# Routed rows in two float16 parts, loaded by transposing DMAs, with the weights stationary in the first expert products

### What is the reference?

```python
# x: 8 x 512 tokens of 256 features
xn = _layernorm(x, axis=-1)
scores = jax.nn.sigmoid(xn @ router_w)
_, top_idx = jax.lax.top_k(scores + expert_bias, 2)
top_scores = jnp.take_along_axis(scores, top_idx, axis=-1)
gates = jnp.sum(jax.nn.one_hot(top_idx, 16) * top_scores[..., None], axis=-2)
def body(acc, ws):           # one of 16 experts; w1, w2: 256 x 256, w3: 256 x 256
    w1, w2, w3, g = ws
    return (acc + ((silu(xf @ w1) * (xf @ w2)) @ w3) * g[:, None], None)
routed, _ = jax.lax.scan(body, jnp.zeros_like(xf), (routed_w1, routed_w2, routed_w3, gf))
x = x + attention(xn) + shared_feed_forward(xn) + routed
```

### Which lines change?

The layer norm's rows are kept as float16 high (by ScalarE) and low (by GpSimd) side by side, 1,024 bytes a row as before, and scattered like that. A transposing DMA loads 256 rows at once as 512 features by 256 rows, into one of four buffers cut from the attention weights' space. In the first products the weights are now stationary, in blocks of 128 hidden features, and 128 rows move; the result has hidden features on the partitions, so neither the rows nor the hidden values are transposed on TensorE. The loops on TensorE and on the DMA-issuing engine unroll four pairs, and the second products run one pair behind the first. Core of the diff:

```diff
-        xs_dram = nc.dram_tensor("rows_by_slot", (NT * P, D), F32, kind="Internal").ap()
+        xs_dram = nc.dram_tensor("rows_by_slot", (NT * P, 2 * D), F16, kind="Internal").ap()
...
+        xn = xn_area.bitcast(F16).rearrange("p (t d) -> p t d", t=NTOK)
...
-        r_x = [[wcut(D, F16) for _ in range(2)] for _ in range(2)]
+        r_x = [wa[i // 2].rearrange("p i k d -> p (i k d)")[:, (i % 2) * 4 * 2 * P:(i % 2 + 1) * 4 * 2 * P]
+               .rearrange("p (c t) -> p c t", c=2 * KD) for i in range(4)]
...
-            def load_rows(r, par):
-                sp.dma_start(xs[par], xs_pairs[r] if isinstance(r, int) else
-                             xs_pairs[bass.ds(r, 1)].rearrange("a p t d -> p (a t) d")).then_inc(s[f"xs_in{par}"], 16)
+            def load_rows(r, q):
+                rows = xs_dram[r * 2 * P:(r + 1) * 2 * P] if isinstance(r, int) else xs_dram[bass.ds(r * (2 * P), 2 * P)]
+                sp.dma_start_transpose(r_x[q], rows).then_inc(s[f"xs_in{q}"], 16)
...
+            def routed(r, q):
+                sp.wait_ge(s["ab_full"], 2 * r - 6)
+                load_rows(r, q)
+                store_rows(r + (-LAG), q % 2)
...
             def keep_rows(n, par):
-                pool.wait_ge(s["xn_made"], n + 1)
+                pool.wait_ge(s["xn_split"], n + 1)
...
-                nc.gpsimd.tensor_copy(dst, xnr[par]).then_inc(s["xn_kept"], 1)
+                nc.gpsimd.tensor_tensor(dst[:, :, D:], xnr[par], dst[:, :, 0:D], ALU.subtract).then_inc(s["xn_kept"], 1)
...
+            def rows_high(n, par):
+                act.wait_ge(s["xn_made"], n + 1)
+                dst = xn[:, n * TB:(n + 1) * TB, :] if isinstance(n, int) else xn[:, bass.ds(n * TB, TB), :]
+                ev.activation(dst[:, :, 0:D], xnr[par], ACT.Identity).then_inc(s["xn_split"], 1)
...
             def h_high(r, par):
-                act.wait_ge(s["rh_full"], r + 1)
-                ev.activation(r_hh[0][par], ps[:, 4 + par, :], ACT.Identity).then_inc(s["rh_high"], 1)
+                act.wait_ge(s["r_h_done"], 2 * r + 2)
+                ev.activation(r_hh[0][par], r_h[par], ACT.Identity).then_inc(s["rh_high"], 1)
...
-                v.tensor_tensor(r_hh[1][par], ps[:, 4 + par, :], r_hh[0][par], ALU.subtract).then_inc(s["rh_low"], 1)
+                v.tensor_tensor(r_hh[1][par], r_h[par], r_hh[0][par], ALU.subtract).then_inc(s["rh_low"], 1)
...
-            def gate_up(r, par, free=True, experts=None):
+            def gate_up(r, q, free=True, experts=None):
+                par = q % 2
...
-                pe.wait_ge(s["rx_low"], r + 1)
+                pe.wait_ge(s[f"xs_in{q}"], (r + (-q)) * 4 + 16)
+                if free:
+                    pe.wait_ge(s["r_h_done"], 2 * r - 2)
...
-                    for n, (x, w) in enumerate(((0, 0), (0, 1), (1, 0))):
-                        for k in range(KD):
-                            at_ = (2 * j + k) * P
-                            i = mm(ps[:, j, :], r_x[x][par][:, at_:at_ + P], weights_at(e, w * EXPERT + k * 2 * RH, 2 * RH),
-                                   start=(n == 0 and k == 0), stop=(n == 2 and k == KD - 1))
+                    for c in range(2 * RH // P):
+                        for n, (x, w) in enumerate(((0, 0), (0, 1), (1, 0))):
+                            for k in range(KD):
+                                i = mm(ps[:, 4 * par + j, c * P:(c + 1) * P],
+                                       weights_at(e, w * EXPERT + k * 2 * RH + c * P, P), r_x[q][:, KD * x + k, j * P:(j + 1) * P],
+                                       start=(n == 0 and k == 0), stop=(n == 2 and k == KD - 1))
...
+            def routed(r, q):
+                up_experts, down_experts = experts_of(r), experts_of(r + (-1))
+                gate_up(r, q, experts=up_experts)
+                routed_down(r + (-1), 1 - q % 2, experts=down_experts)
+
+            quads(pe, routed, 4, NR)
```

More of the change, by code:

```diff
@@ L129, in moe_layer @@
         x_rows = a["L0_attn_hidden_states"].rearrange("b (t p) d -> b p t d", p=P)
-        xs_pairs = xs_dram.rearrange("(r t p) d -> r p t d", p=P, t=2)
         ys_pairs = ys_dram.rearrange("(r t p) d -> r p t d", p=P, t=2)
@@ L191, in moe_layer @@
         assert at[0] <= (NE + 1) * EXPERT - NTOK * D, at[0]
-        xn = arena[:, (NE + 1) * EXPERT - NTOK * D:].rearrange("p (t d) -> p t d", t=NTOK)
+        xn_area = arena[:, (NE + 1) * EXPERT - NTOK * D:]
+        xn = xn_area.bitcast(F16).rearrange("p (t d) -> p t d", t=NTOK)
         group_of = {e: ((e + 2) * EXPERT - ((NE + 1) * EXPERT - NTOK * D) - 1) // D // (NTOK // GROUPS) for e in range(E_EARLY, NE)}
@@ L202, in moe_layer @@
         w12_raw = work[:, 2080:2080 + 2 * KD * SH].rearrange("p (i k h) -> p i k h", i=2, k=KD)
-        w3_raw = xn[:, NTOK - SC:, :]
+        w3_raw = xn_area.rearrange("p (t d) -> p t d", t=NTOK)[:, NTOK - SC:, :]
         wat = [0]
@@ L215, in moe_layer @@
         assert wat[0] <= 2080 + 2 * KD * SH
-        xs = [wcut(2 * D).rearrange("p (t d) -> p t d", t=2) for _ in range(2)]
-        assert wat[0] <= 2080 + 2 * KD * SH, wat[0]
-        wat[0] = 0
-        r_x = [[wcut(D, F16) for _ in range(2)] for _ in range(2)]
+        wat[0] = 2 * L
+        r_x = [wa[i // 2].rearrange("p i k d -> p (i k d)")[:, (i % 2) * 4 * 2 * P:(i % 2 + 1) * 4 * 2 * P]
+               .rearrange("p (c t) -> p c t", c=2 * KD) for i in range(4)]
         r_silu = [wcut(RH) for _ in range(2)]
@@ L280, in moe_layer @@
             "raw_in_early a_full silu_done h_done hh_high hh_low y_full y_in0 y_in1 y_done y2_stored0 y2_stored1 "
-            "xs_in0 xs_in1 rx_full rx_high rx_low ab_full r_silu_done r_h_done rh_full rh_high rh_low "
+            "xs_in0 xs_in1 xs_in2 xs_in3 xn_split ab_full r_silu_done r_h_done rh_high rh_low "
             "ry_full ry_done ys_stored0 ys_stored1 "
@@ L298, in pairs, with quads @@
                     body(i * 2 + (first + j), (first + j) % 2)
+        def quads(eng, body, first, last):
+            with eng.Fori(0, (last - first) // 4) as i:
+                for j in range(4):
+                    body(i * 4 + (first + j), (first + j) % 4)
         @block.sync
@@ L313, in _ @@
             sp.dma_start(xs_dram.rearrange("(p a) d -> p a d", p=P),
-                         zero[:, :].unsqueeze(1).to_broadcast([P, NT, D])).then_inc(s["xs_zeroed"], 16)
+                         zero[:, :].bitcast(F16).unsqueeze(1).to_broadcast([P, NT, 2 * D])).then_inc(s["xs_zeroed"], 16)
             def attention(n, par, load=True):
@@ L329, in _, with shared @@
                 attention(n, n % 2, load=n + 2 < B)
-            def shared(b0, b1, before_last=None):
+            def shared(b0, b1):
                 def load(b, par):
@@ L343, in shared @@
                         load(b + 1, 1 - par)
-                    if before_last and b == b1 - 1:
-                        before_last()
                     if b < B_FIRST:
@@ L382, in store_rows @@
                              ys_pairs[bass.ds(r, 1)].rearrange("a p t d -> p (a t) d"), ys[par]).then_inc(s[f"ys_stored{par}"], 16)
[L384 to L403, removed]
+            for r in range(4):
+                load_rows(r, r)
+            shared(3, B_FIRST)
+            LAG = 6
+            def routed(r, q):
+                sp.wait_ge(s["ab_full"], 2 * r - 6)
+                load_rows(r, q)
+                store_rows(r + (-LAG), q % 2)
+            for r in range(4, 8):
+                sp.wait_ge(s["ab_full"], 2 * r - 6)
+                load_rows(r, r % 4)
+                if r >= LAG:
+                    store_rows(r - LAG, r % 2)
+            quads(sp, routed, 8, NR)
             for r in range(NR - LAG, NR):
@@ L572, in turn @@
                 if nxt:
+                    rows_high(n + 1, 1 - par)
                     x_high(n + 1)
@@ L584, in turn @@
                     ev.activation(gs[0:NH, :], G[0:NH, :], ACT.Exp, bias=gmx[:, :], accum_out=gsum[:, :]).then_inc(s["g_exp"], 1)
+            rows_high(0, 0)
             x_high(0)
@@ L642, in _ @@
                                   scale=scl[:, 10:11]).then_inc(s["routed_high"], 1)
-            def x_high(r, par):
-                act.wait_ge(s["rx_full"], r + 1)
-                ev.activation(r_x[0][par], ps[:, 2 + par, :], ACT.Identity).then_inc(s["rx_high"], 1)
             def gated(r, par):
@@ L651, in gated @@
                     act.wait_ge(s["ab_full"], 2 * r + j + 1)
-                    ev.activation(r_silu[j], ps[:, j, 0:RH], ACT.Silu, scale=inv[:, 8:9]).then_inc(s["r_silu_done"], 1)
+                    ev.activation(r_silu[j], ps[:, 4 * par + j, 0:RH], ACT.Silu, scale=inv[:, 8:9]).then_inc(s["r_silu_done"], 1)
             def h_high(r, par):
-                act.wait_ge(s["rh_full"], r + 1)
-                ev.activation(r_hh[0][par], ps[:, 4 + par, :], ACT.Identity).then_inc(s["rh_high"], 1)
+                act.wait_ge(s["r_h_done"], 2 * r + 2)
+                ev.activation(r_hh[0][par], r_h[par], ACT.Identity).then_inc(s["rh_high"], 1)
```

(67 more changed lines are left out.)

### Where does the old version spend its time?

One profiled execution on the slowest core, in us unless ns is written; L12 is line 12 of the kernel. 1 busy time (PEld: TensorE's weight loads), 2 busy tenths in 40 slices (PEclk: granted clock), 3 DMA queues, 4 the chain that ended last, 5 costly groups with the idle time before them and its releaser, 6 DMA issues.

```text
span 801.0 us, 15781 instructions
## 1 busy us (share of the span) xinstructions
PE 657.0 (82%) x5756; PEld 431.5 (54%) x5757; DVE 533.9 (67%) x989; ACT 300.3 (37%) x503; POOL 201.9 (25%) x175
## 2 busy tenths in 40 slices
PE   0674849769769778899996999899999999998870
PEld 0444546556556554565553555566666666654430
DVE  4788678788788748866885888744545444435664
ACT  1231233313213232333331667555555555532220
POOL 1231222132132010177770000000000000057774
PEclk9987879898898899999998999999999999999996
DMA  8880101011010016358455100233333333246474
GB/s 283 279 274 1 53 2 54 3 52 54 0 52 27 2 53 208 124 178 276 169 172 164 54 27 1 79 106 105 114 111 116 105 105 113 74 146 204 148 248 119
DMA packets 78205, 89.17 MB, mean 111 GB/s; under 512 B 5576, under 2 KB 73552, under 8 KB 78160
## 3 DMA queue, kind: packets, MB, share of 16 engines
q1 hardware_dynamic: 71264, 71.33, 27.6%
q0 software_dynamic: 6176, 16.79, 6.3%
q10 hardware_dynamic: 720, 0.41, 0.2%
HBM read 47.61 MB, written 40.90 MB: 110 GB/s over the span
## 4 chain that ended last, share of the span: by engine, by line
PE 36%; DVE 27%; POOL 18%; issue 11%; ACT 3%; DMA 2%; ACTq 0%; SPq 0%; DVEq 0%; POOLq 0%
PE ps L1453 13%; POOL arena L512 8%; POOL rows_by_slot L501 8%; PE ps L1475 7%; DVE global_q L764 3%; DVE arena L1083 3%; PE ps L1228 2%; DVE softmax_max L811 2%; PE ps L1255 2%; DVE softmax_sum L845 2%; PE ps L1462 2%; PE ps L1431 2%; DVE work L919 2%; ACT arena L637 2%; PE ps L1290 2%
## 5 line engine op out<-in xcount | busy, mean ns | idle before, releaser
L512 POOL DMA_INDIRECT arena<-routed_by_slot,slots x64 | 65.4, 1021 | 287.4 <-DMA routed_by_slot<-work 268.2
L1453 PE MATMUL ps<-arena,work 128*128 x480 | 110.1, 379 | 0.8 <-DVE work L1107 0.8
L1372 PE MATMUL ps<-shared_w_high,work 128*128 128x256 f16 x512 | 79.8, 280 | 27.8 <-ACT work L618 13.9
L618 ACT ACTIVATE work<-work 128x512 f16<-128x512 f32 x64 | 40.3, 630 | 124.8 <-DVE work L919 124.8
L1358 PE MATMUL ps<-xn_T_high,shared_w_high 128*128 128x512 f16 x256 | 78.7, 390 | 3.5 <-DVE slots L992 2.7
L1358 PE MATMUL ps<-xn_T_high,shared_w_low 128*128 128x512 f16 x256 | 78.7, 390 | 0.0
L1372 PEld LDWEIGHTS ps<-shared_w_high,work 128*128 128x128 f16 x512 | 48.5, 100 | 55.0 <-ACT work L618 19.2
L1358 PE MATMUL ps<-xn_T_low,shared_w_high 128*128 128x512 f16 x256 | 77.6, 385 | 0.0
L501 POOL DMA_INDIRECT rows_by_slot<-arena,slots x64 | 63.9, 999 | 51.9 <-DVE slots L992 32.7
L1453 PEld LDWEIGHTS ps<-arena,work 128*128 128x128 f16 x480 | 47.0, 98 | 48.8 <-issue 1.2
L1112 DVE SCALAR_TENSOR_TENSOR work<-ps,w_derived,work 128x256 f32<-128x256 f32 x80 | 38.7, 484 | 46.3 <-ACT work L652 46.3
(11 more groups left out here) (199 smaller groups left out, 1237.8 us busy)
## 6 DMA issues: line engine op xcount, KB each, us to landing
arena<-in_L_ffn_routed_w_dram SPq DMA_DIRECT2D x48, 256.0 KB, 4.8
rows_by_slot<-zeros SPq DMA_DIRECT2D x1, 10240.0 KB, 34.7
work<-rows_by_slot SPq DMA_DIRECT2D x40, 256.0 KB, 2.7
routed_by_slot<-work SPq DMA_DIRECT2D x40, 256.0 KB, 2.2
arena<-_attn_hidden_states_dram SPq DMA_DIRECT2D x8, 512.0 KB, 4.4
x_plus_attention<-arena SPq DMA_DIRECT2D x8, 512.0 KB, 3.2
work<-x_plus_attention SPq DMA_DIRECT2D x8, 512.0 KB, 6.5
plus_shared<-work SPq DMA_DIRECT2D x6, 512.0 KB, 3.2
```

What stands on the lines that cost most here:

```text
L512: pool.indirect_dma_start(out=picked[:, k, t, :], out_offset=None, in_=ys_dram, in_offset=bass.IndirectOffsetOnAxis(ap=slots[:, k, t:t + 1 ...
L618: ev.activation(s_hh[0][q], s_h[q], ACT.Identity).then_inc(s["hh_high"], 1)
L1372: i = mm(ps[:, 4 + 2 * par + t // 2, (t % 2) * D:(t % 2 + 1) * D], s_hh[x][q][:, t * P:(t + 1) * P], w3[w][:, c, :], start=(c == 0 and j = ...
L1453: i = mm(ps[:, j, :], r_x[x][par][:, at_:at_ + P], weights_at(e, w * EXPERT + k * 2 * RH, 2 * RH), start=(n == 0 and k == 0), stop=(n == 2 ...
```

### How long did it take before?

| What | Value |
|---|---|
| Median of three runs | 800.9 us |
| Span of the profiled execution | 801.0 us |
| TensorE busy | 657.0 us (82%) |
| TensorE weight loads | 431.5 us (54%) |
| VectorE busy | 533.9 us (67%) |
| ScalarE busy | 300.3 us (37%) |
| GpSimd busy | 201.9 us (25%) |
| First products (L1453) in the chain that ended last | 13% |
| Second products (L1475) in that chain | 7% |

### What happened to the run time?

Slower: a run takes 10.1% more time than it did.

The changed kernel takes 881.95 us (median of four runs, 880.93 to 882.89) against 800.69 us before (799.58 to 803.12). The ratio is 1.101, with a 95% interval of 1.099 to 1.104: slower by 10%. The prediction was 771 us, with a range of 763 to 820.

What follows compares the result with a forecast made beforehand. TensorE was taken as the bound at 4.77 us a pair; 2.64 + 1.30 = 3.94 us saves 33 us over 40 pairs, so 801 - 33 + 3 = 771 us, range 763 to 820.

Steps and rivals of the forecast that it cites:

- The bound before the change: Over the 40 pairs of row tiles, TensorE was taken as the bound, busy 20.00 of 20.00 us, 4.77 us a pair.
- The transposes that go: Eight TensorE transposes in each pair of row tiles, claimed to take 0.88 us and to be removed.
- The first products: Per pair, 48 products of 128 columns at 0.055 us each, 2.64 us, replacing 12 wide ones at 2.59 us.
- the sum: Per pair, first products 2.64 plus second products 1.30 make 3.94 us, 0.83 us less; 33 us over 40 pairs.
- The start and the tail: Slower start and tail, claimed to take 3 us off the gain.
- The strongest way to slower: Expert products: transposing DMA at 6 us or products at 0.1 us each make the kernel 850 us; chance of slower 0.22.
- Its other suspect: The rows' transposing DMA running at 6 us a pair of tiles; up to 3.2 us would not set the pace.

### Why was the prediction wrong?

The main cause: the change turned TensorE from bound by its array, which multiplies, to bound by its sequencer, the part that reads instructions and computes registers. What loads the sequencer are the register instructions that make an expert's weight addresses. A pair of tiles of the changed kernel has 40 of them instead of 16. With all weight addresses of the first products fixed, and nothing else changed but one load of expert offsets that went with them, the kernel took 773.1 us instead of 882.0; with half of the first products' 32 computations gone it took 802.5 us.

Point by point:

- **The bound before the change** was read rightly. TensorE's array was busy without a gap, and a pair took 4.77 us.
- **The transposes that go** were sized rightly. The prediction put eight at 0.88 us a pair. Putting the four transposes of hidden rows back, together with the wide products, costs 0.44 us a pair.
- **The first products: here the prediction failed.** It said that 48 products of 128 columns take 2.64 us, by a row of such products at 0.055 us each. That row had fixed addresses, and the new products have addresses made from registers. The array's time was right: with fixed addresses they take 2.68 us, and also with register addresses where the address was made earlier. As changed they take 4.30 us, 0.090 us each. With fixed addresses, which is what the row stood for, the kernel took 773.1 us at 4.06 us a pair, against the 771 us and 3.94 of the forecast, so this step carries nearly all of the miss.
- **The gap between pairs** was in no term of the sum. Ahead of each pair's first products the array stood idle for 0.9 us, 1.6 us once in four pairs. The likely account, which no run isolates: before the change wide products of 0.216 us each let the sequencer run ahead, so the register loads and the loop's branch were hidden; now it is behind all the time and they show. With the first products' addresses fixed the gap goes to 0.1 us once in four pairs, though one of the two loads of offsets and the branch remain.
- **The sum**, per pair: -0.88 us for the transposes, +1.71 us for the first products, +0.1 us for the second ones and +1.1 us for the gap make +2.0 us, and 40 pairs 81 us. Measured over the kernel were 81.3 us.
- **The start and the tail** were to cost 3 us. They gave back some instead: in the profiles the stage starts 2.2 us earlier and what follows its last pair is 1.7 us shorter.
- **The strongest way to slower** named the right suspect among two, weight loads with addresses from registers at 0.1 us a product, but the forecast gave the slower side a chance of 0.22 and its range ended at 820 us. Its other suspect, the transposing DMA, is innocent: with it kept and the rows stationary again the kernel took 785.3 us, at 4.34 us a pair and TensorE busy throughout. The forecast let a transposing load cost up to four times a plain one's 0.8 us of the DMA engines before it would set the pace. In that run the DMA engines are busy for 0.47 of 4.34 us, 2.0 us a pair, of which some 1.2 us are the transposing load (an estimate, with the store at 0.8 us as before).

How much the sequencer needs can be estimated. Sixteen computations less made a pair 2.04 us shorter (4.80 instead of 6.84 us), 0.128 us each. Forty of them are 5.1 of the 6.84 us; the remaining 1.7 us are the register loads, the waits, the branch and the products' own instructions together. By the same numbers the kernel before needs about 16 x 0.128 + 1.7 = 3.8 us a pair, under its 4.77, so nothing of it would be seen there. With half of the first products' computations gone the measured 4.80 us is over the array's 3.99 (2.68 + 1.31).

A row of the kernel before could have warned. The products that make attention's values are also 128 columns wide and also take addresses from registers, and its timeline (start, duration, engine, line, operation) has six of them from one start to the same point of the next six:

```profile
200.00 0.35 PE L1228 MATMUL ps<-attn_w_high,xn_T_high 128*128 128x128 f16 x2
200.19 0.28 PE L1228 MATMUL ps<-attn_w_low,xn_T_high 128*128 128x128 f16 x2
200.30 0.28 PE L1228 MATMUL ps<-attn_w_high,xn_T_low 128*128 128x128 f16 x2
200.50 0.39 PE L1228 MATMUL ps<-attn_w_high,xn_T_high 128*127 128x128 f16 x2
```

Six take 0.50 us, 0.083 us each. In the compiled program four register instructions stand among each six, and four at 0.128 us are 0.51 us: nearly the same price, from a stage that the change does not touch. Forty-eight at that pace are 4.0 us; instead of 2.64 in the sum this would have given a pair of 5.3 us, and a slower kernel.

The Trainium skill, "TensorE: Matmul & The Clock Gate", section "Wait — 56ns, not 53.3ns?", puts back-to-back products of 128 columns at 55.6 ns at the upper clock. This case agrees wherever the addresses were ready (2.68 us for 48, 55.8 ns each), and the changed kernel's 90 ns shows that the figure is the array's floor and not a forecast for a loop that computes addresses. The Trainium skill, "Advanced Engine Details and Errata", section "Sequencer Loop", says that the sequencer carries out control instructions itself, while engine instructions are put in a queue. The trace fits this: the array's idle time ahead of the first products is put down to no other engine, and all but 0.1 us of it goes when the computations do.

What stays open: the register loads were not measured apart from the computations. The run meant for it loaded the registers once ahead of the loop, and the addresses were then computed only in one pair of four; it took 788.4 us for both effects together. So the share of the loads and of the branch in the 0.9 and 1.6 us of the gap is not shown.

### What carries over to other kernels?

Before you split products into narrower ones, count the register instructions that stand among them: where addresses depend on a register, each distinct address costs TensorE's sequencer about 0.13 us here, and a product must be wide enough to cover its share. Price such a product from a row that takes its address in the same way, not from one of the same shape. A transpose can be taken off TensorE and given to the DMA, but keep the operand whose address is computed on the moving side, where one address serves 512 columns: with the transposing loads and the wide products this kernel took 785.3 us, 0.981 of the kernel before (0.979 to 0.984).

### What did the runs show of the hardware?

- Making an address in a register took about 0.128 us of TensorE's sequencer (an estimate: 16 fewer made a pair of tiles 2.04 us shorter), while using a ready one cost nothing that was seen: pairs with ready register addresses ran at the pace of fixed ones (2.68 us for 48 products).
- 48 products of 128 columns with 48 weight loads of their own took 2.68 us, against 2.59 us for 12 of 512 columns: weight loads every 56 ns did not slow the products.
- A transposing DMA of 256 rows by 512 float16 took 1.24 us to issue and 3.3 us to land, where a plain load of as many bytes had taken about 0.38 us and 2.7 us.
